# Four buffers for split expert weights, and residual products moved ahead of the softmax, in a four-layer vision tower

### Which function is being tuned?

```python
h = h + _L1_attn_ref(_layernorm(h), L1_attn_w_qkv, L1_attn_w_proj, L1_attn_b_proj)   # out @ w_proj.T + b_proj
...
h = h + _L2_attn_ref(_layernorm(h), ...)
h = h + _L2_ffn_ref(_layernorm(h), L2_ffn_phi, L2_ffn_w1, L2_ffn_b1, L2_ffn_w2, L2_ffn_b2)

def _L2_ffn_ref(x, phi, w1, b1, w2, b2):           # E = 4 experts, S = 256 slots, H = 768
    logits = jnp.einsum('bnd,esd->bnes', x, phi)
    dispatch = softmax(logits, axis=1)             # over tokens
    combine = softmax(logits.reshape(B, N, E * S), axis=-1).reshape(B, N, E, S)
    slots = jnp.einsum('bnd,bnes->besd', x, dispatch)
    h = gelu(jnp.einsum('besd,edh->besh', slots, w1) + b1)
    y = jnp.einsum('besh,ehd->besd', h, w2) + b2
    return jnp.einsum('besd,bnes->bnd', y, combine)
```

### What does the change do?

The high parts of the soft experts' weights get four buffers, two of them in a new tensor; GpSimd no longer waits for `up` before it splits experts 2 and 3, but for the norm ahead of the second attention (n = 4). In the first attention the residual and bias products go behind the values, into bank 1, and the projection with them; the turns and the second group of inverse sums use other banks; the second turn instead of the third waits for all arguments; the second group of inverse sums is turned ahead of the last pair of values.

```diff
+        soft_high = sb("soft_high", 128, SOFT_HIGH)                 # 3072 columns
+        def proj_bank(n):
+            return 1 if n == 2 else 5
...
-        def residual_pe(pe, bias=None):
+        def residual_pe(pe, bias=None, bank=5):
...
+                self.turn_banks = [0, 4, 5, 7, 0, 4] if tag == "a1" else [0, 1]
...
             m.then_inc(c.sems["v_mm"], 1)
+            if c.tag == "a1":
+                residual_pe(pe, "l1_b", proj_bank(c.n))
             stay_warm(pe, WARM["softmax"][c.tag], 2)
...
-                if t == 2:
+                if t == 1 and c.tag == "a1":
                     pe.wait_ge(c.sems["arg"], 3)
...
                     pe.wait_ge(c.sems["inverse"], (first + n) // 2)
+                    pe.wait_ge(c.sems["turn_ev"], c.turn_banks.index(bank) + 1)
...
                 inverse_turned(*INVERSES[0])
+                inverse_turned(*INVERSES[1])
                 weigh_pair(2)
-                inverse_turned(*INVERSES[1])
-                residual_pe(pe, "l1_b")
                 stay_warm(pe, WARM["weigh"][c.tag], 0)
...
-        TURN_BANKS = [0, 1, 4, 5, 0, 1]
-        INVERSES = [(7, 0, 4), (4, 4, 2)]
+        INVERSES = [(7, 0, 4), (5, 4, 2)]
...
-        w1_hi = [parts(f"soft_w1_high{i}", split_at, 2 * HID * i, 2 * HID, DH + 1).rearrange(halves, a=2) for i in range(2)]
+        w1_hi = [parts(f"soft_w1_high{i}", at, 2 * HID * (i % 2), 2 * HID, DH + 1).rearrange(halves, a=2)
+                 for i, at in enumerate((split_at, split_at, soft_high_at, soft_high_at))]
...
                 pool.wait_ge(soft_loaded[e], 48)
-                if e >= 2:
-                    pool.wait_ge(SS["xw_mm"], e - 1)
-                pool.tensor_copy(w1_hi[e % 2], soft_w[e][0]).then_inc(SS["w_split"], 1)
+                if e == 2:
+                    pool.wait_ge(S["ln_xt"], 2 * 4 + 2)
+                pool.tensor_copy(w1_hi[e], soft_w[e][0]).then_inc(SS["w_split"], 1)
                 pool.wait_ge(SS["w_split"], 2 * e + 1)
-                pool.tensor_tensor(w1_lo[e], soft_w[e][0], w1_hi[e % 2], ALU.subtract).then_inc(SS["w_split"], 1)
+                pool.tensor_tensor(w1_lo[e], soft_w[e][0], w1_hi[e], ALU.subtract).then_inc(SS["w_split"], 1)
```

More of the change, by code:

```diff
@@ L59 @@
 BIG_W = 20480
+SOFT_HIGH = 3072
 WARM = {
@@ L127, in vit_tower @@
         inb = sb("inb", 128, 6)
+        soft_high = sb("soft_high", 128, SOFT_HIGH)
+        soft_high_at = nc.sbuf_base - 4 * SOFT_HIGH
         wrouter = sb("wrouter", 128, 2, 17)
@@ L483, in normalize_dve @@
                 v.wait_ge(S["proj_mm"], PROJECTIONS.index(n - 1) + 1)
-                x = ps[:, 5, 0:D]
+                x = ps[:, proj_bank(n - 1), 0:D]
             statistics_dve(v, x)
@@ L545, in xt_ready, with project_pe @@
             eng.wait_ge(S["ln_xt"], 2 * n + 2)
-        def residual_pe(pe, bias=None):
-            pe.matmul(ps[:, 5, 0:D], ident[:, :], h[:, :], start=True, stop=False)
+        def residual_pe(pe, bias=None, bank=5):
+            pe.matmul(ps[:, bank, 0:D], ident[:, :], h[:, :], start=True, stop=False)
             if bias is not None:
-                pe.matmul(ps[:, 5, 0:D], ident[:, :], row(bias), start=False, stop=False)
-        def project_pe(pe, chunks, arrived=lambda chunk: None):
+                pe.matmul(ps[:, bank, 0:D], ident[:, :], row(bias), start=False, stop=False)
+        def project_pe(pe, chunks, arrived=lambda chunk: None, bank=5):
             for c, (lhs, w) in enumerate(chunks):
                 arrived(c)
-                m = pe.matmul(ps[:, 5, 0:D], lhs, w, start=False, stop=c == len(chunks) - 1)
+                m = pe.matmul(ps[:, bank, 0:D], lhs, w, start=False, stop=c == len(chunks) - 1)
             m.then_inc(S["proj_mm"], 1)
@@ L794, in turn @@
                 for i in range(c.per_turn):
-                    m = pe.transpose(ps[:, TURN_BANKS[t], 128 * i:128 * i + 128],
+                    m = pe.transpose(ps[:, c.turn_banks[t], 128 * i:128 * i + 128],
                                      c.p[:, c.per_turn * t + i, :, :].rearrange("p s t -> p (s t)"), ident[:, :])
@@ L876, in attn_pe @@
                 project_pe(pe, [(ht[:, k, :], c.w_o[:, k, :]) for k in range(6)],
-                           lambda k: pe.wait_ge(c.sems["o_ev"], k // 2 + 1))
+                           lambda k: pe.wait_ge(c.sems["o_ev"], k // 2 + 1), proj_bank(c.n))
             elif c.tag == "a2":
@@ L944, in turned_out @@
                     eng.wait_ge(c.sems["turn_mm"], turns + 1)
-                    copy(c.pt[:, u:u + nu, :].rearrange("p u t -> p (u t)"), ps[:, TURN_BANKS[turns], 0:128 * nu])\
+                    copy(c.pt[:, u:u + nu, :].rearrange("p u t -> p (u t)"), ps[:, c.turn_banks[turns], 0:128 * nu])\
                         .then_inc(c.sems["turn_ev"], 1)
@@ L1324, in up @@
                     for k in range(2):
-                        pe.matmul(o, x_hi[:, k, :], w1_hi[q % 2][:, k, cols], start=k == 0, stop=False)
+                        pe.matmul(o, x_hi[:, k, :], w1_hi[q][:, k, cols], start=k == 0, stop=False)
                         pe.matmul(o, x_hi[:, k, :], w1_lo[q][:, k, cols], start=False, stop=False)
-                        m = pe.matmul(o, x_lo[:, k, :], w1_hi[q % 2][:, k, cols], start=False, stop=k == 1)
+                        m = pe.matmul(o, x_lo[:, k, :], w1_hi[q][:, k, cols], start=False, stop=k == 1)
                 m.then_inc(SS["xw_mm"], 1)
```

### What did one profiled run look like?

How to read it: one execution, slowest core, us unless ns; L and a number is a source line. 1 busy time by engine, 2 the same in 40 slices (tenths; PEclk the granted TensorE clock), 3 DMA queues, 4 the chain that set the end, 5 groups by cost and what they waited for, 6 DMA issues and landing times.

```text
span 246.4 us, 4646 instructions; the slowest of 8 cores (241.8 to 246.4 us)
## 1 busy us (share of the span) xinstructions
PE 229.4 (93%) x1867; PEld 177.1 (72%) x1867; DVE 120.5 (49%) x339; ACT 99.4 (40%) x195; POOL 57.1 (23%) x76
## 2 busy tenths in 40 slices
PE   7798999799989999999999998889999899999794
PEld 3586657387868799999595756785967457669793
DVE  1857857712684441132516349796152343453633
ACT  2633146184076441014316357785254212572113
POOL 4998921700000400059100006270000010000000
PEclk9999999999858999999999999999999999999999
DMA  5999999997000394499796084000000000000000
GB/s 113 261 253 232 237 361 327 328 311 278 3 0 3 103 276 136 97 300 291 215 279 172 0 254 181 0 0 0 3 0 3 0 3 0 3 0 3 0 3 13
DMA packets 9766, 31.03 MB, mean 126 GB/s; under 512 B 1792, under 2 KB 3116, under 8 KB 9520
## 3 DMA queue, kind: packets, MB, share of 16 engines
q1 hardware_dynamic: 9600, 30.14, 42.5%
q10 hardware_dynamic: 144, 0.59, 0.6%
HBM read 30.64 MB, written 0.08 MB: 125 GB/s over the span
## 4 chain that ended last, share of the span: by engine, by line
PE 74%; DVE 14%; ACT 4%; DMA 3%; issue 2%; SPq 1%; DVEq 0%; ACTq 0%
PE ps L1109 9%; PE ps L183 8%; PE ps L1133 7%; PE ps L759 5%; PE ps L1120 5%; PE ps L1349 5%; PE ps L1369 4%; DMA early<-in_pl_w 3%; PE ps L784 3%; PE ps L559 2%; PE ps L1338 2%; PE ps L795 2%; DVE early L402 2%; PE ps L1339 2%; PE ps L1306 1%
## 5 line engine op out<-in xcount | busy, mean ns | idle before, releaser
L183 PE MATMUL ps<-idle 128*128 128x512 bf16 x191 | 50.1, 393 | 1.3 <-POOL idle L1659 1.3
L183 PEld LDWEIGHTS ps<-idle 128*128 128x128 bf16 x191 | 19.2, 102 | 18.1 <-issue 2.9
L178 ACT ACT_TABLE_LOAD x21 | 26.9, 1283 | 1.1 <-PEq L1875 0.7
L1153 ACT ACTIVATE early<-ps 128x408 f32<-128x408 f32 (+2 forms) x18 | 7.6, 422 | 39.3 <-PE ps L1120 30.3
L1109 PE MATMUL ps<-xm,big_w 128*128 128x102 f32 (+1 forms) x192 | 23.2, 270 | 0.0
L1212 DVE TENSOR_TENSOR ht<-early,ps 128x408 f32<-128x408 f32 (+2 forms) x18 | 8.5, 470 | 28.6 <-ACT early L1153 19.7
L1109 PEld LDWEIGHTS ps<-xm,big_w 128*128 128x128 f32 (+1 forms) x192 | 21.5, 182 | 0.8
L1133 PE MATMUL ps<-big_w,ht 128*128 128x192 f32 (+1 forms) x96 | 18.4, 331 | 1.3 <-DVE ht L1212 1.3
L1429 POOL CAST soft_w_high<-big_w 97x1536 fp32r<-97x1536 f32 x4 | 5.9, 1464 | 57.9 <-PE ps L1327 36.5
L1133 PEld LDWEIGHTS ps<-big_w,ht 128*128 128x128 f32 (+1 forms) x96 | 15.3, 190 | 1.6 <-DVE ht L1212 1.5
L384 POOL TENSOR_SCALAR early<-ident,vec 96x96 f32<-96x96 f32 x27 | 14.4, 548 | 3.1 <-DMA ident<-in_ident 3.1
(11 more groups left out here) (252 smaller groups left out, 413.9 us busy)
## 6 DMA issues: line engine op xcount, KB each, us to landing
big_w<-in_m_up SPq DMA_DIRECT2D x8, 768.0 KB, 20.7
big_w<-in_soft_w SPq DMA_DIRECT2D x8, 576.0 KB
big_w<-in_m_down SPq DMA_DIRECT2D x8, 384.0 KB, 21.2
big_w<-in_m_up SPq DMA_DIRECT2D x8, 288.0 KB, 6.1
attn_w<-in_a_k SPq DMA_DIRECT2D x2, 576.0 KB, 11.5
big_w<-in_m_down SPq DMA_DIRECT2D x8, 144.0 KB, 7.9
attn_w<-in_m_shared_up SPq DMA_DIRECT2D x1, 1152.0 KB, 7.7
rows<-in_rows SPq DMA_DIRECT2D x1, 872.5 KB
```

Of the source, the lines that this page charges most:

```text
L178: act.activation(warm[:, c:c + 1], eps[:, :], fn)
L183: pe.matmul(ps[:, bank, :], idle[:, 0:128], idle, start=True, stop=True)
```

### How fast was the old version?

| | before |
|---|---|
| time, median of 3 runs | 246.78 us (246.68 to 248.14) |
| the profiled execution: time, span of the slowest core | 248.19 us, 246.4 us (core 0) |
| spans of all cores | 241.8 to 246.4 us |
| mean granted TensorE clock, core 0 / all cores | 0.979 / 0.979 to 0.998 |
| granted clock on core 0, 66 to 75 us (first attention) | 0.50 |
| granted clock on core 1, 68 to 75 us | 1.00 |
| busy: TensorE, VectorE, ScalarE, GpSimd | 93%, 49%, 40%, 23% |
| the chain that ended last | TensorE 74%, VectorE 14%, ScalarE 4%, DMA 3% |

### What was predicted before the run?

The prediction took TensorE as the bound (93% busy), with VectorE and TensorE's order deciding at the changed places. It summed 246.8 - 1.0 (soft experts) - 0.2 (first attention) = 245.6 us, range 244.0 to 246.9.

### Faster or slower?

The kernel now needs 0.86% less time.

| | before | after |
|---|---|---|
| time, median of 20 runs each | 248.04 us (246.30 to 249.67) | 245.68 us (244.37 to 246.97) |
| ratio, 95% interval | | 0.9914 (0.9892 to 0.9936) |
| profiled execution: time, slowest span | 248.19, 246.4 us | 245.89, 244.1 us |
| lowest mean granted clock of a core, profiled execution | 0.979 | 0.984 |

What follows compares the result with a forecast made beforehand.

Steps and rivals of the forecast that it cites:

- the sum: Whole kernel: 246.8 us less 1.0 us for the soft experts and 0.2 us for the first attention gives 245.6 us.
- the soft experts, -1.0 us: Soft mixture: with GpSimd's casts moved away, the first dispatch-weight product falls from 2.02 to about 1.01 us: -1.0 us.
- no price in the second attention: Second attention: some 10 us of GpSimd work moves there, but most VectorE work reads PSUM: net cost 0.
- one all-SBUF product: Second attention: VectorE's product at 131.89 us may wait 0.4 us, hidden by the later eviction of the values.
- The rival: Second attention: VectorE waits out GpSimd operations up to 3.5 us; some 3 us lost, about 248.8 us; no separate chance given.
- the first attention, -0.2 us: First attention, slowest core: residual products leave the path before the projection but push the turns; net about -0.2 us.
- a path of TensorE (-0.45 us): First attention, before the projection: without residual products TensorE is ready at 79.0, first normalised output at about 79.2: -0.45 us.
- push the turns by 0.6 us: First attention, slowest core: at clock 0.50 the moved products take about 1.3 us against 0.68 us idle, delaying the turns 0.6 us.
- partly regained when the clock rises: First attention, slowest core: part of the turns' 0.6 us delay is won back as the clock rises; no separate size given.

### Why the time came out as it did

The kernel became faster by some 2.1 us of 248.0 (ratio 0.9914, 0.9892 to 0.9936). Two causes of about equal size were shown by running each part alone: the soft experts' four buffers with GpSimd's earlier casts, ratio 0.996 (about 1.0 us), and the first attention's new order, ratio 0.9949 (about 1.3 us), which gains because it fills a gap of TensorE and so ends a half-clock stretch earlier. The time, 245.68 us, lies in the predicted range and close to the predicted 245.6 us. But the sum that led there gave -1.2 us from a base of 246.8 us, the median of three runs; over 20 runs the kernel before takes 248.04 us and the gain is nearly twice the sum. The low base and the missing microsecond offset each other; that the time was met so closely is luck.

**Right: the soft experts, -1.0 us.** The prediction said that VectorE's first dispatch-weight product takes 2.02 us only because GpSimd casts weights beside it, and that all behind hangs on it. With the casts gone to the second attention it takes 1.01 us, and the stretch up to the first hidden product shrank from 13.49 to 12.48 us. The Trainium skill, page "SBUF — State Buffer", section "Who interferes with whom", says that a VectorE instruction with two SBUF inputs contends with a GpSimd instruction that reads SBUF, and that the ports they share are "an exclusive lock". The traces agree: when GpSimd was let start its splits without waiting for the norm, a product-and-sum of 0.42 us, issued 0.07 us behind a subtraction of 3.42 us, took 3.56 us.

**Right: no price in the second attention.** The prediction let one all-SBUF product there wait 0.4 us, hidden by a later eviction. It waited 0.11 us (0.59 against 0.48), and the stage took 20.27 us against 20.28. The rival, that VectorE's work there waits out GpSimd operations of up to 3.5 us each, did not come about; that work reads PSUM or reduces, and beside the subtraction its products from PSUM kept their 0.48 us. As a mechanism it is real: without the wait for the norm GpSimd ran over the SBUF-to-SBUF instructions ahead of and in the norm instead, three of them waited, and the kernel took 2.4% longer than before (ratio 1.0236, from two executions). So the place of the splits carries this half of the change, not the buffers alone.

**Wrong: the first attention, -0.2 us.** The prediction had the four residual products leave a path of TensorE (-0.45 us), and on the slowest core, at half clock, push the turns by 0.6 us, "partly regained when the clock rises". Two things failed in it.

The first is the path. On cores whose clock never falls the stage takes 21.02 us against 21.09: 0.07 us, not 0.45. The first normalised output comes 18.23 us after the stage's start in both kernels; TensorE waits for it now where it computed residuals before. The prediction counted from the modelled end of the residual products, 79.65 us on the slowest core, to that output at 79.2 us; but the projection already began at 79.49 us there, and after the change it still begins 0.14 us behind the output. About 0.15 us could be won, and half of it was.

The second is what the products do where they went. The push came: after the change the turns began, on cores with a half-clock stretch of 6.8 us, 13.95 to 14.35 us after the stage's start, against 13.63 us on the slowest core before. It was more than regained. The prediction took the end of the half-clock stretch as given and did not price the regain (-0.45 + 0.6 us is +0.15, not -0.2). That end depends on what TensorE does in the meantime. Before, TensorE had nothing to do for 0.68 us ahead of the turns, and core 0 stayed at a granted clock of 0.50 (1.2 GHz) for 10.2 us; with the gap filled, the clock was back at 1.00 (2.4 GHz) after 6.8 us on such a core, and the stage takes 22.8 us there and not 24.1. By the mean clocks of the cores, in 26 of 29 executions before at least one core had the long stretch, and in 25 the slowest core was such a one; after the change none had it in 20. That the filling counts, and not the move, was shown both ways. Three more idle products in the old kernel, with nothing moved, gave a ratio of 0.9965. Three fewer in the changed kernel left it at 0.9955, where the soft experts' part alone gives 0.996, with the long stretches back in 9 of 11 executions. The Trainium skill, page "TensorE: Matmul & The Clock Gate", section "Part 1: The HAM clock gate", puts it as "the default state is throttled, and activity releases the throttle"; the traces agree for these two cores, with 1.32 of 2.00 us busy ahead of the turns where the clock stayed low and 2.00 of 2.00 where it came back.

Left open: why the clock falls at all between 63 and 67 us, where TensorE is busy 2.00 of 2.00 us with short score products and idle products, and why only on some cores; and why its low stretch, with the gap the same, lasted 10.2 us where the clock fell 7.6 to 8.2 us after the stage's start, 3.4 us where it fell after 8.6 to 9.1 us, and 6.8 us after that. Nothing was run on that.

### What carries over to other kernels?

When a change adds work to an engine's idle time, ask what the idle time does to TensorE's clock on the slowest core before charging the work as a delay: here 1.3 us of added products at half clock made the kernel about 1.3 us faster (0.0051 x 247.9 us with this part alone). Look at the clock of every core, not at the mean: the time is that of the slowest core, here one with the longest low stretch in 25 of 29 executions, and a change that gains 0.07 us on a core at full clock can still move it by 1.3 us. Put GpSimd's SBUF work beside VectorE work that reads PSUM or only reduces, and keep it off a chain of short SBUF-to-SBUF instructions, where each can wait out a whole GpSimd instruction.

### What did the runs show of the hardware?

- On cores whose clock fell 7.6 to 8.3 us into the first attention, a gap of 0.7 to 1.1 us of TensorE decided whether half clock lasted 10.2 us (5 cores with the gap) or 6.8 us (9 cores without), worth about 1.3 us of time; idle products fill it too (ratio 0.9965, against 0.9949 for the moved products).
- VectorE's cast from SBUF to SBUF, its scaling, and its products of two SBUF operands waited until GpSimd's running cast or subtraction ended (0.26 to 1.36 us, 0.57 to 3.71 us for two, 0.42 to 3.56 us). Its statistics on SBUF kept 0.36 us, and products that read PSUM beside a GpSimd subtraction kept 0.48 us.
- Letting 10 us of GpSimd work start some 4 us earlier made the kernel some 3% slower (1.0236 / 0.9914, the former from two executions), about 8 us, where it was expected to cost 2 to 4 us: three VectorE instructions in a row waited, not one.
